# Local attention: the transposed outputs are copied from PSUM by VectorE, and the order of the units is drawn up from other times

### What does this kernel compute?

```python
x = x + mamba(layernorm(x)) + experts(layernorm(x))
xn = layernorm(x)
x = x + geodesic_attention(xn) + local_ffn(xn)

def _layer(x, wqkv, qs, ksc, wo, lg, lb, w1, b1, w2, b2):
    b, n, _ = x.shape
    h = shift_token(x)
    qkv = h @ wqkv
    q, k, v = jnp.split(qkv, 3, axis=-1)
    ...
    q = l2norm(q) * qs
    k = l2norm(k) * ksc
    q, k = rotary_xpos(q, k)
    o = local_attention(q, k, v)
    o = o.transpose(0, 2, 1, 3).reshape(b, n, INNER)
    x = x + o @ wo
    h = shift_token(x)
    mu = h.mean(-1, keepdims=True)
    var = h.var(-1, keepdims=True)
    h = (h - mu) / jnp.sqrt(var + 1e-05) * lg + lb
    h = h @ w1 + b1
    a, g = jnp.split(h, 2, axis=-1)
    h = a * jax.nn.gelu(g, approximate=False)
    x = x + h @ w2 + b2
    return x
```

### Which lines change?

The copy of unit oT moves from ScalarE's program to VectorE's: an activation with the function Copy becomes a tensor_copy, and its semaphore is renamed. The scheduler's table says so too. Other entries of the scheduler are new as well: some durations, the time after which a result counts as landed (LANDS), a term OVERLAP taken off each ScalarE and VectorE stage, SWITCH, and every offset in LATER and STREAM. So the order of all units on all engines, and their PSUM banks, are drawn up anew; the other instructions compute what they did. The numbers inside LATER and STREAM are cut here.

```diff
--- before.py
+++ after.py
@@ -72,46 +72,48 @@
     "g_ev": [("ACT", 0.6)], "g_avT": [("PE", 0.44), ("DVE", 1.05)], "g_oT": [("PE", 0.44), ("ACT", 0.6)],
     "g_out": [("PE", 0.89), ("DVE", 0.68)], "out": [("DVE", 0.69), ("SP", 0.1)], "zeros": [("DVE", 0.34)],
     "shift": [("PE", 0.22), ("ACT", 0.97)], "norm": [("DVE", 0.17), ("ACT", 0.5)], "qn": [("DVE", 1.22)], "heads": [("PE", 0.88), ("ACT", 1.03)],
-    "score": [("PE", 1.0), ("DVE", 0.61)], "pt": [("PE", 2.32), ("ACT", 0.7)], "pv": [("PE", 0.64)], "on": [("DVE", 0.78)],
-    "oT": [("PE", 0.44), ("ACT", 0.6)], "wo": [("PE", 1.83), ("DVE", 0.42)], "ln": [("PE", 0.69), ("DVE", 0.77), ("ACT", 0.54)],
+    "score": [("PE", 1.0), ("DVE", 0.68)], "pt": [("PE", 2.32), ("ACT", 0.7)], "pv": [("PE", 0.64)], "on": [("DVE", 0.78)],
+    "oT": [("PE", 0.44), ("DVE", 0.61)], "wo": [("PE", 1.83), ("DVE", 0.42)], "ln": [("PE", 0.69), ("DVE", 0.77), ("ACT", 0.54)],
     "ln2": [("DVE", 0.72)], "lnT": [("PE", 0.22), ("DVE", 0.54)], "up": [("PE", 0.86)], "gelu": [("ACT", 1.2)],
     "hid": [("DVE", 0.48)], "down": [("PE", 1.34), ("DVE", 0.42)],
 }
 
-LANDS = {"PE": 0.27, "ACT": 0.12, "DVE": 0.12, "SP": 4.5, "POOL": 0.15}
+LANDS = {"PE": 0.27, "ACT": 0.21, "DVE": 0.2, "SP": 4.5, "POOL": 0.15}
 LOAD_TIME = 1.29
 CLOCK = 0.88
+OVERLAP = {"ACT": 0.09, "DVE": 0.08}
 
 DUAL = ("m_du", "m_bx", "m_scan", "m_hc", "m_fin", "qn", "g_hd")
 POOLED = ("g_sub", "qkv")
 
 NEEDS = {"e_ln": "ln", "e_route": "ln", "m_weights": "ln", "m_dt": "ln", "m_ex": "ln", "f_ln": "ln", "g_norm": "ln", "g_ln": "ln", "g_pow": "ln",
          "norm": "ln", "pt": "ln", "ln": "ln", "m_in": "silu", "g_tan": "tan", "gelu": "gelu"}
-SWITCH = 127.0
-
-LATER = {"down": 9, "e_down": 27, "e_lg": -177, "e_ln": 421, "e_load": -1379, "e_place": 30, "e_pre": -533, "e_route": -824,
...
-
-STREAM = {("e", 0): 131, ("e", 1): 87, ("e", 2): 61, ("e", 3): 65, ("e", 4): 580, ("e", 5): 193, ("e", 6): 235,
...
+SWITCH = 136.0
+
+LATER = {"down": 9, "e_down": 53, "e_lg": -238, "e_ln": 250, "e_load": -1680, "e_place": -96, "e_pre": -329, "e_route": -896,
...
+
+STREAM = {("e", 0): 159, ("e", 1): 83, ("e", 2): 50, ("e", 3): 100, ("e", 4): 507, ("e", 5): 205, ("e", 6): 278,
...
 
 LOADED = [15.0, 24.0]
 
@@ -127,9 +129,9 @@
 def durations(unit):
     u, n, b, k = unit
     if u == "e_xt" and n >= GJ[1]:
-        return [("PE", 0.11), ("DVE", 0.22)]
+        return [("PE", 0.11), ("DVE", 0.28)]
     if u == "e_up" and n >= GJ[1]:
-        return [("PE", 0.89), ("DVE", 0.82)]
+        return [("PE", 0.89), ("DVE", 1.12)]
     if u == "m_in":
         return [("PE", 0.86), ("ACT", 0.62)] if k % 2 else [("PE", 0.86), ("DVE", 3.15), ("ACT", 0.62)]
     if u == "e_scat":
@@ -144,7 +146,7 @@
 
 
 def stages(unit):
-    return [(e, time / CLOCK if e == "PE" else time) for e, time in durations(unit)]
+    return [(e, time / CLOCK if e == "PE" else time - OVERLAP.get(e, 0.0)) for e, time in durations(unit)]
 
 
 def stream(unit):
@@ -784,7 +786,7 @@
         v_nm, a_rq, v_qn, p_hd, a_qk = sem2("v_nm"), sem2("a_rq"), sem2("v_qn"), sem2("p_hd"), sem2("a_qk")
         p_sc, v_mx, p_pt, a_pt, p_o, v_oo = (sem2("p_sc"), sem2("v_mx"), sem2("p_pt"), sem2("a_pt"), sem2("p_o"),
                                           sem2("v_oo"))
-        p_oT, a_oT, p_up, a_ge, v_hid = sem2("p_oT"), sem2("a_oT"), sem2("p_up"), sem2("a_ge"), sem2("v_hid")
+        p_oT, v_oT, p_up, a_ge, v_hid = sem2("p_oT"), sem2("v_oT"), sem2("p_up"), sem2("a_ge"), sem2("v_hid")
 
         p_res, v_xa, v_st, a_lr, v_hn, v_h2, v_xd = (sem2("p_res"), sem2("v_xa"), sem2("v_st"), sem2("a_lr"), sem2("v_hn"), sem2("v_h2"),
                                                    sem2("v_xd"))
@@ -1186,10 +1188,10 @@
                     for j in range(4):
                         e = transpose(lb()[:, j * P:(j + 1) * P], oo[b][:, k, j * P:(j + 1) * P])
                     e.then_inc(p_oT[b], 1)
-                    read_by(unit, a_oT[b], 2 * n + k + 1)
+                    read_by(unit, v_oT[b], 2 * n + k + 1)
                 elif u == "wo":
                     into(unit)
-                    t.wait_ge(a_oT[b], 2 * (n + 1))
+                    t.wait_ge(v_oT[b], 2 * (n + 1))
                     for h in range(2):
                         for j in range(4):
                             e = t.matmul(lb()[:, h * P:(h + 1) * P], oT[b][:, j, h * P:(h + 1) * P], w_lo[:, l, j], start=j == 0, stop=j == 3)
@@ -1424,9 +1426,6 @@
                     if mm:
                         a.wait_ge(p_o[bb], mm)
                     a.activation(PT[k % 2][:, :, 0:SC], two_banks(unit)[:, :, 0:SC], ACT.Exp).then_inc(a_pt[b], 1)
-                elif u == "oT":
-                    a.wait_ge(p_oT[b], 2 * n + k + 1)
-                    a.activation(oT[b][:, :, k * P:(k + 1) * P], lb().rearrange("p (a t) -> p a t", a=4), ACT.Copy).then_inc(a_oT[b], 1)
                 elif u == "ln":
                     use(LN_EXP)
                     r_ = lrstd[:, 2 * b:2 * b + 2]
@@ -1697,6 +1696,9 @@
                         v.wait_ge(p_hd[b], 2 * (n + 1))
                     v.tensor_tensor(oo[b].rearrange("p t (h e) -> p t h e", e=LD)[:, :, h0:h0 + m], o_[:, :, :, 0:LD],
                                     bc(r_.unsqueeze(3), [P, 2, m, LD]), ALU.mult).then_inc(v_oo[b], 1)
+                elif u == "oT":
+                    v.wait_ge(p_oT[b], 2 * n + k + 1)
+                    v.tensor_copy(oT[b][:, :, k * P:(k + 1) * P], lb().rearrange("p (a t) -> p a t", a=4)).then_inc(v_oT[b], 1)
                 elif u == "wo":
                     v.wait_ge(p_res[b], 4 * n + 1)
                     if l == 0 and n:
```

More of the change, by code:

```diff
@@ L101 @@
-STREAM = {("e", 0): 131, ("e", 1): 87, ("e", 2): 61, ("e", 3): 65, ("e", 4): 580, ("e", 5): 193, ("e", 6): 235,
[13 rows of a table removed]
+SWITCH = 136.0
+LATER = {"down": 9, "e_down": 53, "e_lg": -238, "e_ln": 250, "e_load": -1680, "e_place": -96, "e_pre": -329, "e_route": -896,
+         "e_scat": 902, "e_store": -1354, "e_tr": 340, "e_up": 33, "e_xn": -120, "e_xt": -125, "f_ln": 364, "f_tr": -974,
+         "f_xn": 72, "f_yg": 775, "g_av": 132, "g_avT": -567, "g_ev": -1386, "g_hd": -30, "g_ln": 882, "g_norm": -216, "g_oT":
+         492, "g_out": 127, "g_pow": 733, "g_qkv": 75, "g_score": 53, "g_sq": 78, "g_sub": 878, "g_tan": 47, "gelu": -668,
+         "heads": 46, "hid": -29, "l_weights": -43, "ln": -100, "ln2": 5, "lnT": 13, "m_B": 973, "m_C": -207, "m_bx": 66,
+         "m_dt": 21, "m_du": -64, "m_ex": -13, "m_fin": 581, "m_hc": 87, "m_in": -11, "m_load": 379, "m_out": -1953, "m_scan":
+         1495, "m_sum": 13, "m_turn": -359, "m_weights": -730, "m_xp": 1777, "norm": -7, "oT": -7, "on": -148, "out": 317,
+         "pt": -33, "pv": 73, "qkv": 40, "qn": -55, "score": -5, "shift": -43, "up": -70, "wo": 29, "x_load": -186, "zeros":
+         529}
```

### What does the profiler show before the change?

How to read it: one execution, slowest core, us unless ns; L and a number is a source line. 1 busy time by engine, 2 the same in 40 slices (tenths; PEclk the granted TensorE clock), 3 DMA queues, 4 the chain that set the end, 5 groups by cost and what they waited for, 6 DMA issues and landing times.

```text
span 2227.9 us, 37707 instructions
## 1 busy us (share of the span) xinstructions
PE 1918.6 (86%) x13746; PEld 1454.8 (65%) x13746; DVE 1749.3 (79%) x2649; ACT 1716.7 (77%) x2817; POOL 606.3 (27%) x272
## 2 busy tenths in 40 slices
PE   3677988989897889898889987899789989899997
PEld 2564766778575667667666666667666767676776
DVE  4889897675899889869976799779987898856553
ACT  2446787838887478897888989887888787897987
POOL 2351222222231033421242223403233132313221
PEclk9788888999998988999888998999889998898989
DMA  7651112442111111011200121011100111000000
GB/s 238 223 181 54 48 57 72 131 144 69 59 63 48 49 44 57 30 40 48 67 17 4 49 62 53 11 53 39 62 11 11 62 54 48 1 1 6 1 1 6
DMA packets 67687, 126.74 MB, mean 57 GB/s; under 512 B 8852, under 2 KB 40276, under 8 KB 67380
## 3 DMA queue, kind: packets, MB, share of 16 engines
q1 hardware_dynamic: 61808, 113.19, 16.2%
q0 software_dynamic: 2816, 7.21, 0.9%
q10 hardware_dynamic: 2884, 3.93, 0.5%
HBM read 111.46 MB, written 12.85 MB: 56 GB/s over the span
## 4 chain that ended last, share of the span: by engine, by line
PE 39%; DVE 25%; issue 17%; ACT 14%; DMA 2%; SPq 2%; POOL 0%; DVEq 0%; another core or an unknown queue 0%; ACTq 0%; POOLq 0%
PE ps L815 6%; DVE hB L1536 5%; PE ps L1063 4%; PE ps L1123 3%; DVE hB L1530 3%; PE ps L1159 2%; DVE hB L1542 2%; PE ps L1195 2%; ACT L810 2%; PE ps L1013 2%; PE ps L1166 2%; PE ps L1165 2%; DVE lss L1659 2%; DVE rb L1666 2%; ACT arena L1374 2%
## 5 line engine op out<-in xcount | busy, mean ns | idle before, releaser
L1823 POOL TENSOR_TENSOR arena<-arena 128x1024 f32<-128x1024 f32 x128 | 345.8, 2724 | 755.9 <-ACT arena L1353 755.8
L1827 POOL TENSOR_TENSOR arena<-arena,rb 128x1024 f32<-128x1024 f32 x64 | 166.2, 2596 | 672.0 <-DVE rb L1666 672.0
L1536 DVE TENSOR_TENSOR_SCAN hB<-dA,hB 128x1024 f32<-128x1024 f32 x128 | 316.7, 2479 | 0.7 <-ACT dA L1312 0.5
L815 PE MATMUL ps<-w_ident,arena 128*128 128x128 f32 x879 | 158.4, 333 | 104.9 <-DVE arena L1469 30.7
L815 PEld LDWEIGHTS ps<-w_ident,arena 128*128 128x128 f32 x879 | 127.5, 173 | 136.3 <-issue 81.2
L1374 ACT ACTIVATE arena<-arena 128x256 f32<-128x256 f32 x512 | 205.4, 402 | 2.0
L1312 ACT ACTIVATE dA<-mv,w_A_log 128x510 f32<-128x510 f32 x256 | 168.5, 712 | 49.3 <-DVE hB L1536 48.6
L1123 PE MATMUL ps<-w_l_wqkv,arena 128*128 128x512 f32 x384 | 196.3, 640 | 10.5 <-DVE nmx L1684 6.2
L810 ACT ACT_TABLE_LOAD x147 | 188.6, 1283 | 15.3 <-issue 12.7
L1530 DVE TENSOR_TENSOR hB<-BC,mv 128x1024 f32<-128x1024 f32 x128 | 189.3, 1483 | 13.8 <-PE ps L1013 10.8
L1607 DVE TENSOR_SCALAR arena<-ps 128x1024 f32<-128x1024 f32 x128 | 155.2, 1217 | 40.6 <-PE ps L1063 40.5
(11 more groups left out here) (222 smaller groups left out, 4554.6 us busy)
## 6 DMA issues: line engine op xcount, KB each, us to landing
BC<-bc_d SPq DMA_DIRECT2D x128, 512.0 KB
BC<-in_experts SPq DMA_DIRECT2D x16, 514.0 KB
arena<-in_experts SPq DMA_DIRECT2D x15, 514.0 KB
mv<-in_experts SPq DMA_DIRECT2D x15, 514.0 KB, 3.6
arena<-in_x SPq DMA_DIRECT2D x8, 256.0 KB, 5.6
xnT_d<-arena SPq DMA_DIRECT2D x8, 256.0 KB, 4.9
hB<-xnT_d SPq DMA_DIRECT2D x8, 256.0 KB
x<-in_x SPq DMA_DIRECT2D x8, 256.0 KB, 4.0
```

The lines of the kernel that those rows point to most:

```text
L815: return t.transpose(out_, in_, ident[0:k, 0:k])
L1536: v.tensor_tensor_scan(hf, flat2(dA[k % 2]), hf, 0.0, ALU.mult, ALU.add).then_inc(v_scan, 1)
L1823: g.tensor_tensor(la[m % 2][:, half], la[m % 2][:, half], cl[m % 2][:, half], ALU.subtract).then_inc(g_sub, 1)
```

### What were the times without the change?

| what | before |
|---|---|
| median of 3 runs | 2231.05 us (2231.03 to 2246.01) |
| profiled execution, its own time | 2229.43 us |
| span in the profile | 2227.9 us |
| granted TensorE clock, mean | 0.892 of full speed |
| busy: TensorE, VectorE, ScalarE, GpSimd | 1918.6, 1749.3, 1716.7, 606.3 us |

### What happened to the run time?

Slower: a run takes 1.4% more time than it did.

The kernel after takes 2264.93 us (median of 4 runs, 2259.22 to 2266.60) against 2231.04 us before. The ratio is 1.0137, with a 95% interval from 1.0095 to 1.0178: the kernel became slower by 1.4%. The profiled execution took 2259.22 us, its span is 2257.9 us, 30.0 us longer than before.

What follows compares the result with a forecast made beforehand. The prediction took no engine alone as the bound, but how well the fixed order keeps TensorE fed. With the copies near a draw and 12 us won by the new order, 2231 - 12 = 2219 us, range 2195 to 2240 us.

Steps and rivals of the forecast that it cites:

- No engine bounds the kernel alone: Whole span: TensorE busy 86%, VectorE 79%, ScalarE 77%; time set by how well the fixed order keeps TensorE fed.
- The copy on VectorE takes up to 690 ns: The 64 oT copies: 36.4 us leave ScalarE, at most 44.2 us land on VectorE, by its copy of the same shape.
- VectorE was forecast at 1793 us: VectorE's busy time over the span after the move: about 1793 us (80.5%), with ScalarE at about 1680 us (75.4%).
- The copies cost between -4 and +4 us: Moving the oT copies, by itself: near a draw in the middle, a small gain at the end; -4 to +4 us.
- The sum: Whole kernel: 2231 us less 12 us from the new order gives 2219 us.
- A plan from durations nearer to the traced ones: Whole order: the redrawn plan wins 4% of TensorE's 309 us idle, 12 us; five fewer table loads would save ScalarE 6.4.
- The last stretch with an idle VectorE: Last 228 us, scan over: the move takes 3.7 us off ScalarE, of which TensorE lets perhaps 2 us through.
- The strongest way to the slow side: Scan part: half of VectorE's added 44 us lengthens the chain, order gives nothing: 2253 us; slower by over 1% 0.11.

### Why was the prediction wrong?

The forecast was 2219 us, in a range of 2195 to 2240 us; measured were 2264.9 us, 1.4% above the kernel before.

The main cause is the new order of the units and not the engine of the copies. What shows it is the kernel after with its 64 copies left on VectorE, its PSUM banks and instructions kept, and nothing but the order of the units mended, single units being shifted by a few places until the scheduler's simulated end is that of the old order: it takes 2244.3 us in place of 2264.9 us (1.0052 times before in place of 1.0137), some 19 of the 31 us that the change had cost by the ratios. Between such mended orders the engine of the copies is worth only 5 to 8 us (2244.3 and 2247.3 us with them on VectorE, 2239.6 us on ScalarE). The scheduler's own clock, which simulates a plan, agrees: by one and the same set of tables, those of the kernel after, the new order ends 34.5 us after the old one.

In the traces, the part of the loss that mending takes back lies in the scan part and not in the longer stretch behind it. The kernel after leaves more work until the scans are over (318.4 us follow them, 279.6 us before the change), but so does its mended order (319.7 us). What differs is the end of the scans, at 1939.5 us in the kernel after and at 1921.3 us in the mended one.

Point by point:

- No engine bounds the kernel alone, and the time is set by how well the order keeps TensorE fed. Right for the larger part: TensorE's idle time rose by 22.3 us. Another 7.7 us of the span are a longer busy time of TensorE, at a mean granted clock of 0.889 in place of 0.892, and for that the prediction had no term. In slower orders this part is larger: with the copies alone moved to VectorE in the old order, busy time and idle time of TensorE rose by 26.1 us each, at a granted clock of 0.879.
- The copy on VectorE takes up to 690 ns, 44.2 us in all. Right: 684 ns and 42.2 us. VectorE was forecast at 1793 us and came to 1780.6 us; the scan part's products and scans were 18.2 us shorter than before (674.3 against 692.5 us).
- The copies cost between -4 and +4 us. A little low, and only for an order made for them, where they cost 5 to 8 us. For the 5 us the intervals of the two ratios overlap widely (1.0022 to 1.0081 and 1.0001 to 1.0049), for the 8 us they only touch. In the old order, which was made for ScalarE, the same move costs 53 us (ratio 1.0238, 2284.7 us); the output projection then waits 24.6 us for the copies in place of 3.0 us. The sum had looked at busy shares alone and had no term for where a copy stands in its new queue.
- A plan from durations nearer to the traced ones wins 4% of TensorE's idle time, 12 us, with perhaps five table loads fewer. This is the step that failed, and with the wrong sign: TensorE's idle time rose by 22.3 us, and the table loads from 147 to 149. The tables alone didn't make the order better. By the scheduler's own clock, a plan drawn from the new tables with the old offsets and the copies on ScalarE ends at 2270.7 us, and with the new offsets and the copies on VectorE, which is the kernel after, at 2221.1 us; the order that came from the old tables and offsets ends at 2186.6 us under the same new tables, 34.5 us before that of the kernel after. It can't be seen either that the new tables as a whole are the nearer ones: the old ones put the end of the kernel before at 2232.9 us, 2 us from the chip's 2231.0, and the new ones 44 us below it.
- The last stretch with an idle VectorE was to give 2 us. No run shows this term by itself. ScalarE was busy 81% of the stretch behind the scans (256.3 of 318 us) in place of 85% (239.2 of 280), but the stretch was longer and TensorE idle in it for 15.1 us more.
- The strongest way to the slow side was to come from VectorE's chain in the scan part, at 2253 us. The time came out near it, 12 us beyond, but not by that way, so the nearness is luck. VectorE's share of the chain rose from 25 to 26% and its idle time stayed (478.6 and 477.3 us), which looks like a bound on VectorE; yet the mended order, with the 64 copies still on VectorE, took back 19 us, and giving them to ScalarE there a further 5 us only.

What stays open: of the 34 us by the medians (31 by the ratios), mending the order gives back some 19 to 21, and the engine of the copies some 5. The remaining 6 to 10 us weren't attributed. All three mended orders run 0.25 to 0.75% above the old order although the clock sees them as equal. The order of before was not put through the same mending, so how much that alone gains on any order isn't known. Nor was it shown whether the lower granted clock follows from the order's idle gaps or the other way round. Held against the new tables' clock, the chip's medians lie 44 us above it for the kernel before and 44 us for the one after, so their difference is just the clock's; but they lie 73 us above it with the copies moved in the old order, 20 us with the copies put back in the new one, and 53 to 61 us in the mended ones. By the old tables the kernel after would have been 70 us slower than the one before, where the chip shows 34. The clock orders plans within some tens of us and not finer. It wasn't tried whether other offsets under the new tables would reach a better order than the old one.

### What carries over to other kernels?

In a statically ordered program an instruction and the order are one choice: here 64 copies of 0.68 us, moved to another engine inside a fixed order, cost 53 us, and the same move inside an order fitted to it 5 to 8 us, about a seventh. When a change also replaces the tables by which orders are judged, walk the old order under the new tables before believing the new end: here that one comparison turns a gain of 12 us into a loss of 34. A redrawn order is to be held against the old one before it is trusted: with the copies on VectorE in the table and all offsets as they were, the redrawn kernel took 2325.4 us here. And where work is only put off to a later stretch, a longer last stretch isn't yet a loss; compare where the stretches before it end.

### What did the hardware show beside that?

The same VectorE instruction has one usual length and now and then a far longer one. The product ahead of the scan in the kernel before, as min/median/max in ns:

```profile
L1530 DVE TENSOR_TENSOR hB<-BC,mv x128: 1198/1218/7798, 62.2 to 1914.3; 128x1024 f32<-128x1024 f32 x128
```

Its longest instance stands in the timeline beside three GpSimd subtractions that began 0.26 us earlier (start us, length us):

```profile
665.27 6.97 POOL L1823 TENSOR_TENSOR arena<-arena 128x1024 f32<-128x1024 f32 x3
665.53 7.80 DVE L1530 TENSOR_TENSOR hB<-BC,mv 128x1024 f32<-128x1024 f32 x1
```

VectorE's product ends 1.1 us after GpSimd's row does: it looks as if it had waited until GpSimd was through. The Trainium skill, GPSIMD Engine Reference, section 1, Specifications, says that GpSimd's SBUF interfaces are shared with VectorE, with contention for VectorE instructions that have two SBUF inputs; this product has two, and the trace agrees. The copies of this change, which read PSUM, stayed between 665 and 693 ns in the kernel after, in all 64 instances. The mean of the product is 1483 ns before, 1434 ns after and 1272 ns in the mended order, with the median at 1218 ns in all three. It is thus a figure of the order too, and not of the instruction alone.
